# A graph layer on one core: edge groups merged in pairs, eight adds to the table without a wait between

### What is the reference?

```python
# x: 50000 x 256, edge_attr: 12500 x 256, dst sorted, every W block 256 x 256
aggr = segment_sum(edge_attr, dst, num_segments=50000)
h = relu(concat([x, aggr], -1) @ W1 + b1)
h = relu(h @ W2 + b2)
out = layernorm(x + h @ W3 + b3)        # over the last axis, eps 1e-5
```

### What does the change do?

The 24 whole groups are taken as 12 pairs of 1024 edges. The first group of a pair (n odd) gets, besides its own merge, the matching edges of the second: `count_cross` makes four 128 x 512 masks that compare the second group's targets with the first group's, and `merge` multiplies the second group's high and low parts by them into the same sums. The counts of these matches are added to the second group's own, so that a target which the first group has covered sends the second group's edge to a spare row; the spare rows are doubled to 1024. As no two of the pair's adds meet in a table row, the second group's four adds no longer wait for the first's. The sums lie in four buffers instead of two, in the space of `y`, which the second phase uses later. The short group's adds go over 112 lanes instead of 106, the further lanes with sums of zero. Loads and preparation of the second group of a pair move to other units.

```diff
+        def sums_of(n):
+            return y[:, n // 2 % 2, n % 2, :, :]
...
             for n in range(GROUPS + 1):
                 P, J = group_shape(n)
+                if n == 0:
+                    P = add_lanes
+                    pool.wait_ge(tail_set, 2)
                 pool.wait_ge(own_known, n + 1)
                 pool.wait_ge(sums_copied, n + 1)
-                reached(pool, added, 16 * subs_ahead(n))
+                if n and not wide(n - 1):
+                    pool.wait_ge(added, 16 * subs_ahead(n))
...
+            def count_cross(n, subs):
+                for last in [m for m in range(n) if wide(m)][-1:]:
+                    dve.wait_ge(transposed, unit_of_group(last) + 1)
+                for j in subs:
+                    chunk = group_id(n + 1) * SUB + j
+                    nc.vector.tensor_scalar(
+                        cross[:, j, :], dst_row[:, n % E_RING, :], dst_f[:, chunk:chunk + 1], None,
+                        ALU.is_equal, ALU.add, accum_out=n_cross[:, j:j + 1]).then_inc(cross_done, 1)
...
+                for group in range(1, GROUPS, 2):
+                    ahead = unit_of_group(group) - u.c
+                    if ahead == 5:
+                        same_of(group, range(SUB - 1))
+                    if ahead == 4:
+                        same_of(group, range(SUB - 1, SUB))
+                        low_edges(group)
+                        own_rows(group)
+                    if ahead == 3 and wide(group):
+                        count_cross(group, range(0, SUB // 2))
+                    if ahead == 2:
+                        low_edges(group + 1)
+                        if wide(group):
+                            count_cross(group, range(SUB // 2, SUB))
+                    if ahead == 1:
+                        same_of(group + 1, range(SUB - 1))
+                    if ahead == 0:
+                        same_of(group + 1, range(SUB - 1, SUB))
+                        own_rows(group + 1)
...
             def merge(v, n):
...
-                pe.wait_ge(e_split, n + 1)
+                pe.wait_ge(e_split, n + (2 if wide(n) else 1))
                 pe.wait_ge(same_done, subs_ahead(n + 1))
+                if wide(n):
+                    pe.wait_ge(cross_done, SUB * wide_ahead(n + 1))
...
+                    if wide(n):
+                        for j in range(SUB):
+                            for e in (e_hi, e_lo):
+                                nc.tensor.matmul(to, e[:, (n + 1) % 2, j, cols], cross[:, j, :],
+                                                 start=j == 0 and e is e_hi, stop=False)
```

More of the change, by code:

```diff
@@ L102, in bass_gnn_residual_norm @@
     CLEAR0 = KEPT * STEP
-    assert CLEAR0 + CLEARS * CLEAR >= nodes + SUB * LANES
+    assert CLEAR0 + CLEARS * CLEAR >= nodes + 2 * SUB * LANES and GROUPS % 2 == 0
+    add_lanes = -(-edge_lanes // 16) * 16
     assert KEPT % RING == 0 and (A_LOOP[1] - A_LOOP[0]) % RING == 0
@@ L150, in group_at, with wide, wide_ahead, unit_of_group @@
         return None
+    def wide(n):
+        return n % 2 == 1
+    def wide_ahead(n):
+        return sum(wide(m) for m in range(n))
+    def unit_of_group(n):
+        return units.index(("group", n))
     def group_id(n):
@@ L227, in bass_gnn_residual_norm @@
         upto = sb("upto", [LANES, SUB + 1, LANES])
-        spare = sb("spare", [LANES, SUB])
-        spare_i = sb("spare_i", [LANES, SUB], INT32)
+        spare = sb("spare", [LANES, 2 * SUB])
+        spare_i = sb("spare_i", [LANES, 2 * SUB], INT32)
         xin = sb("xin", [LANES, 2, 2, SUB, D])
@@ L261, in bass_gnn_residual_norm @@
         own_shift = sb("own_shift", [LANES, SUB])
-        sums = sb("sums", [LANES, 2, SUB, D])
+        cross = sb("cross", [LANES, SUB, STEP], FP32R)
+        n_cross = sb("n_cross", [LANES, SUB])
+        n_all = sb("n_all", [LANES, SUB])
         vT = [ctx.enter_context(nc.psum_tensor(f"vT{n}", [LANES, KD, STEP], FP32)) for n in range(2)]
@@ L295, in bass_gnn_residual_norm @@
             sem("same_done"), sem("own_shift_done"), sem("own_known"))
+        cross_done, all_known, tail_set = sem("cross_done"), sem("all_known"), sem("tail_set")
         z_summed, xb3_done = sem("z_summed"), sem("xb3_done")
@@ L476, in phase1 @@
                     load_later()
[L477 to L482, removed]
+                for group in range(GROUPS + 1 - E_RING):
+                    at = (FIRST_GROUP - 2 if group == 0 else unit_of_group(group) - 1 if group % 2
+                          else unit_of_group(group - 1) + 1)
+                    if u.c == at:
+                        sp.wait_ge(e_split, group + 1)
+                        sp.wait_ge(same_done, subs_ahead(group + 1))
+                        if wide(group):
+                            sp.wait_ge(cross_done, SUB * wide_ahead(group + 1))
+                        load_group(group + E_RING)
             run_phase1(sp, phase1)
@@ L531, in _ @@
             nc.gpsimd.memset(eps[:, :], EPS).then_inc(constants, 1)
-            nc.gpsimd.iota(spare_i[:, :], pattern=[[LANES, SUB]], base=nodes, channel_multiplier=1
+            nc.gpsimd.iota(spare_i[:, :], pattern=[[LANES, 2 * SUB]], base=nodes, channel_multiplier=1
                            ).then_inc(constants, 1)
@@ L548, in _ @@
                 [LANES, CLEAR_SUB, D])).then_inc(fresh_set, 1)
+            nc.gpsimd.tensor_copy(own_i[:, LINES:CHUNKS], spare_i[:, 0:TAIL_SUB]).then_inc(tail_set, 1)
+            nc.gpsimd.memset(sums_of(0)[:, 0:TAIL_SUB, :], 0.0).then_inc(tail_set, 1)
             pool.wait_ge(cleared, 16 * CLEARS)
@@ L560, in _ @@
                     nc.gpsimd.indirect_dma_start(
-                        out=table[:, :], in_=sums[0:P, n % 2, j, :], in_offset=None,
+                        out=table[:, :], in_=sums_of(n)[0:P, j, :], in_offset=None,
                         out_offset=bass.IndirectOffsetOnAxis(ap=own_i[0:P, chunk:chunk + 1], axis=0),
@@ L607, in phase1 @@
                     reached(act, rows_done, done.count(plus=1))
-                    reached(act, added, 16 * subs_ahead(group - 1) if group > 1 else 0)
-                    nc.scalar.copy(sums[0:P, group % 2, 0:J, :], acc[done.slot(2)][0:P, 0:J, :]
+                    if group == 0:
+                        act.wait_ge(tail_set, 2)
+                    if group >= 4:
+                        last = group - 4
+                        act.wait_ge(added, 16 * subs_ahead(last + (2 if wide(last) else 1)))
+                    nc.scalar.copy(sums_of(group)[0:P, 0:J, :], acc[done.slot(2)][0:P, 0:J, :]
                                    ).then_inc(sums_copied, 1)
@@ L618, in phase1 @@
                     high_of(u + 1, *shape_at(u + 1), False)
-                group = group_at(u + 4)
-                if group is not None:
+                for group in range(GROUPS + 1):
+                    at = (FIRST_GROUP - 4 if group == 0 else unit_of_group(group) - 5 if group % 2
+                          else unit_of_group(group - 1) - 3)
+                    if u.c != at:
+                        continue
                     P, J = group_shape(group)
@@ L624, in phase1 @@
                     if group >= 2:
-                        act.wait_ge(transposed, units.index(("group", group - 2)) + 1)
+                        act.wait_ge(transposed, unit_of_group(group - 2) + 1)
                     nc.scalar.copy(e_hi[0:P, group % 2, 0:J, :], e_in[0:P, group % E_RING, 0:J, :]
@@ L706, in count_same, with same_of, low_edges @@
                         accum_out=n_upto[0:P, n % 2, j:j + 1]).then_inc(same_done, 1)
+            def same_of(n, subs):
+                dve.wait_ge(dst_row_loaded[n % E_RING], 16 * (n // E_RING + 1))
+                if n >= 2:
+                    dve.wait_ge(transposed, unit_of_group(n - 2) + 1)
+                count_same(n, subs)
+            def low_edges(n):
+                P, J = group_shape(n)
+                dve.wait_ge(e_high, n + 1)
+                nc.vector.tensor_tensor(
+                    e_lo[0:P, n % 2, 0:J, :], e_in[0:P, n % E_RING, 0:J, :],
+                    e_hi[0:P, n % 2, 0:J, :].bitcast(FP32), ALU.subtract).then_inc(e_split, 1)
+            def count_cross(n, subs):
[6 more added lines that the diff above has]
+                        ALU.is_equal, ALU.add, accum_out=n_cross[:, j:j + 1]).then_inc(cross_done, 1)
             def own_rows(n):
@@ L712, in own_rows @@
                 reached(dve, own_known, n)
+                counts = n_upto[0:P, n % 2, 0:J]
+                if n == 0:
+                    dve.wait_ge(tail_set, 1)
+                if n and wide(n - 1):
+                    dve.wait_ge(cross_done, SUB * wide_ahead(n))
+                    nc.vector.tensor_tensor(n_all[:, :], counts, n_cross[:, :], ALU.add
+                                            ).then_inc(all_known, 1)
+                    dve.wait_ge(all_known, wide_ahead(n))
+                    counts = n_all[:, :]
                 nc.vector.scalar_tensor_tensor(
```

(32 more changed lines are left out.)

### What did one profiled run look like?

The page is one execution under the profiler, slowest core; times in us unless marked ns, Lnnn a source line. Parts: engine busy times, 40 slices in busy tenths (PEclk is TensorE's granted clock), DMA queues, the critical chain, the costliest instruction groups (busy, mean ns, idle before and its releaser), DMA issues.

```text
span 1233.1 us, 24750 instructions
## 1 busy us (share of the span) xinstructions
PE 1167.8 (95%) x8456; PEld 1100.1 (89%) x8456; DVE 918.6 (74%) x1741; ACT 756.2 (61%) x1197; POOL 492.6 (40%) x250
## 2 busy tenths in 40 slices
PE   9999997988998989995999999999999999999995
PEld 9999997988988889994989999999998899999995
DVE  5666665744544545531899999999999999999996
ACT  2222222434444435442788888888888888888886
POOL 1000000144544445443134334333337767767762
PEclk9999998999989989996999999999999999999998
DMA  8999999879999789796365665656667777777874
GB/s 269 401 402 408 408 391 379 282 190 224 237 217 252 181 210 252 181 239 209 147 263 219 248 248 236 249 229 242 263 253 304 318 324 309 326 317 312 322 250 151
DMA packets 93665, 334.93 MB, mean 272 GB/s; under 512 B 11302, under 2 KB 37806, under 8 KB 65070
## 3 DMA queue, kind: packets, MB, share of 16 engines
q1 hardware_dynamic: 78058, 321.37, 69.7%
q0 software_dynamic: 15552, 12.82, 8.5%
HBM read 196.00 MB, written 138.14 MB: 271 GB/s over the span
## 4 chain that ended last, share of the span: by engine, by line
PE 65%; DMA 14%; POOL 8%; issue 7%; DVE 4%; ACT 1%; DVEq 0%; POOLq 0%; ACTq 0%; SPq 0%
PE acc L894 33%; PE acc L951 21%; DMA z_table<-sums,own_i 12%; PE vT L856 10%; POOL z_table L560 8%; DMA z_table<-zout 1%; DMA xin<-in_x_dram 1%; PE vT L872 1%; DVE y L802 1%; ACT v_hi L600 1%; DVE h_lo L831 1%; DVE stats L821 1%; DMA zin<-z_table 1%; DVE v_lo L690 1%; DVE v_lo L687 0%
## 5 line engine op out<-in xcount | busy, mean ns | idle before, releaser
L581 POOL TENSOR_TENSOR xin<-xin,bias 128x1024 f32<-128x1024 f32 (+1 forms) x98 | 235.0, 2429 | 325.3 <-DMA xin<-in_x_dram 325.3
L560 POOL DMA_INDIRECT z_table<-sums,own_i x98 | 157.1, 1603 | 390.0 <-issue 254.0
L690 DVE TENSOR_TENSOR v_lo<-vT,v_hi 128x1024 fp32r<-128x1024 f32 (+2 forms) x123 | 149.4, 1215 | 186.4 <-ACT v_hi L600 186.2
L600 ACT CAST v_hi<-vT 128x1024 fp32r<-128x1024 f32 (+2 forms) x123 | 124.5, 1012 | 182.7 <-PE vT L856 162.1
L653 ACT ACTIVATE y<-y,minus_mean,rstd 128x256 f32<-128x256 f32 (+1 forms) x392 | 203.4, 601 | 3.8 <-DVE minus_mean L812 3.8
L641 ACT ACTIVATE h_hi<-acc,bias 128x512 fp32r<-128x512 f32 (+1 forms) x196 | 134.9, 688 | 104.9 <-PE acc L951 99.6
L894 PE MATMUL acc<-hi_w1x,v_hi 128*128 128x256 f32 (+1 forms) x784 | 168.8, 297 | 23.1 <-DVE v_lo L690 23.0
L894 PE MATMUL acc<-hi_w,h_hi 128*128 128x256 f32 (+1 forms) x784 | 164.5, 291 | 1.4 <-DVE y L802 1.4
L894 PE MATMUL acc<-lo_w1x,v_hi 128*128 128x256 f32 (+1 forms) x784 | 162.4, 289 | 0.0
L894 PE MATMUL acc<-hi_w1x,v_lo 128*128 128x256 f32 (+1 forms) x784 | 161.6, 288 | 0.0
L894 PE MATMUL acc<-hi_w,h_lo 128*128 128x256 f32 (+1 forms) x784 | 156.8, 281 | 0.0
(11 more groups left out here) (71 smaller groups left out, 2163.2 us busy)
## 6 DMA issues: line engine op xcount, KB each, us to landing
xin<-in_x_dram SPq DMA_DIRECT2D x75, 1024.0 KB
out_dram<-y SPq DMA_DIRECT2D x48, 1024.0 KB, 3.9
zin<-z_table SPq DMA_DIRECT2D x47, 1024.0 KB, 4.8
z_table<-zout SPq DMA_DIRECT2D x28, 1024.0 KB, 10.4
z_table<-fresh SPq DMA_DIRECT2D x25, 896.0 KB, 12.2
xin<-in_x_dram SPq DMA_DIRECT2D x80, 256.0 KB
z_rest<-zout SPq DMA_DIRECT2D x80, 256.0 KB, 4.6
zout<-z_rest SPq DMA_DIRECT2D x20, 1024.0 KB, 6.7
```

The costliest lines, as they stand in the source:

```text
L560: nc.gpsimd.indirect_dma_start(out=table[:, :], in_=sums[0:P, n % 2, j, :], in_offset=None, out_offset=bass.IndirectOffsetOnAxis(ap=own_i[ ...
L581: nc.gpsimd.tensor_tensor(xin[0:P, half, t, :, :], xin[0:P, half, t, :, :], bias3[0:P, :].unsqueeze(1).to_broadcast([P, SUB, D]), ALU.add) ...
L600: nc.scalar.copy(to, of).then_inc(high, 1)
L690: nc.vector.tensor_tensor(to, of, hi, ALU.subtract).then_inc(split, 1)
```

### How long did it take before?

| | |
|---|---|
| median of 3 runs | 1240.61 us (1240.47 to 1244.3) |
| profiled execution, its own time | 1234.85 us |
| its span | 1233.1 us |
| TensorE busy | 1167.8 us, 95% |
| VectorE busy | 918.6 us, 74% |
| ScalarE busy | 756.2 us, 61% |
| GpSimd busy | 492.6 us, 40% |
| mean granted TensorE clock | 0.973 |
| indirect adds | 98, 239.5 to 555.7 us |

### What did the forecast say?

TensorE was to replace the adds as the pace: 558.5 - 27 - 10 + 44 + 26 = 591 us, where its second phase had started at 570; less 4, about 16 us more. Forecast 1256 us, 1234 to 1272 8 times in 10.

### Faster or slower?

The edit cost 3.4% of the run time.

The changed kernel takes 1279.34 us (median of 4 runs, 1277.21 to 1282.1), where the kernel before takes 1240.54 us in the same comparison: slower, ratio 1.0341, 95% interval 1.0292 to 1.0389.

The account below looks back on a forecast made before the run.

Parts of the forecast that it names:

- TensorE no longer idles for the adds: Group stretch of the first phase: TensorE's 27 us of idle between 215 and 558.5 us goes.
- TensorE's clock won back: Group stretch, where TensorE's granted clock was 0.96: perhaps 10 us to be won back.
- new matmuls: Group stretch: 12 x 16 added matmuls of 512 columns, starting 0.23 us apart, cost TensorE 44 us.
- new wait for masks and low half: Merge in each pair waits for VectorE's last two cross masks and next low half: about 2.2 us, 26 in all.
- clock lost after that wait: Group stretch: the prediction named no clock loss after the merge's new waits, only their 26 us.
- end of TensorE's first phase: TensorE was to end the first phase at 591 us, from 558.5 before.
- idle time between the phases: Before the second phase: adds land before TensorE is done, so its 11.4 us of idle goes.
- second phase: After the first phase: with a warm clock, some 4 us less.
- The forecast's other way: Group stretch: masks ready in time, without the 26 us, 1230 us; faster by over 0.3% was given 0.18.

### Why the prediction had the direction right and the size wrong

The forecast was 1256 us, 15 us slower; the kernel became 39 us slower, 1279 us.

**The main cause.** TensorE's own work and a new wait on it replace the adds as the pace of the group stretch. With the 192 new matmuls left out, TensorE ended the first phase 45.2 us earlier and the kernel took 1227 us; with the masks made one unit earlier and all work kept, it ended 35.3 us earlier and the kernel took 1242 us. Together they are 80 us, against some 41 us that the end of TensorE's waits for the adds gave back; no run has both out. The wait between the two fours of adds is off the path: with it put back the kernel took 1282.6 us, the same within the intervals. Whether it would count again with the masks early, no run shows.

The terms, for the profiled executions:

| step of the prediction | predicted, us | measured, us |
|---|---|---|
| TensorE no longer idles for the adds | -27 | -27.4 |
| TensorE's clock won back | -10 | -14.1 |
| new matmuls | +44 | +44.2 |
| new wait for masks and low half | +26 | +27.3 |
| clock lost after that wait | 0 | +10.1 |
| end of TensorE's first phase | +33 | +40.1 |
| idle time between the phases | -11.4 | -2.2 |
| second phase | -4 | +5.3 |

The clock's -14.1 is the busy time before, 316.1 us, less that of the kernel with early masks at full clock, 346.2, without its 12 x 16 x 0.23 = 44.2 us of new matmuls; left out, these took 45.2 us of busy time with them. 27.3 us is all of TensorE's idle time in the stretch; 26.5 of them are the masks. The stretches compared differ by up to 8 matmuls at their edges, about 1 us in either clock term. The forecast's own terms add up to 17.6 us more, where it gave 16 and then 15; the profiled executions lie 43.1 apart. Of the missing 25.5 us the clock is 6.0 (10.1 lost, less 4.1 more won back), the idle time between the phases 9.2, the second phase 9.3.

**What held.** That TensorE, not the adds, sets the pace afterwards; the price of the matmuls; the wait, its place and its size: 2.2 us a pair, VectorE making the last masks behind `v_lo`. The forecast's other way, masks ready in time and 1230 us, came out at 1242 us when they were made one unit earlier: 9.3 us of idle time between the phases stayed there too.

**First step that failed, in order of time: the clock.** The forecast let TensorE win back 10 us of low clock and gave the new waits no price but their length. But five of the twelve waits of 2.2 us were followed by a run of matmuls of 512 columns 0.43 us apart instead of 0.22, at a granted clock of 0.50 in the one read closely, and pairs with such a run took some 29.8 us instead of 28.2. The Trainium skill, in "TensorE: Matmul & The Clock Gate", section "Wait — 56ns, not 53.3ns?", has 426.7 ns for 512 columns at the low level and about 216 ns at the high one; the 0.43 us here agrees, and the 0.22 to 0.23 us lie up to 0.015 us above the other figure. With the waits gone and all work kept, the granted clock of the stretch was 1.00 instead of 0.98 and 10.1 us of busy time went with them; with the new matmuls gone and the waits kept it stayed at 0.98.

**Second step that failed: the idle time between the phases.** The forecast took all 11.4 us off, since the adds land before TensorE is done. They did: the last was issued at 580.9 us, TensorE ended at 598.6. But the adds were only a part of that idle time. In the kernel before, the last tile's store had left SyncE at 560.4 us and the adds held the table's first load until 563.7, 3.2 us; then the load took 6.3 us to land. In the changed kernel it left at 600.45, right behind the last tile's store, without a wait for adds, and took 7.3 us. So 3.2 us went, 1.05 came back, and 9.2 us stayed. With the load put ahead of that store it left 4 us earlier, took 9.1 us to land, and 6.0 us were left.

**Third step that failed: the second phase.** The forecast took 4 us off it for a warm clock; it took 5.3 us more. The 4 us were there at its start: from TensorE's first transpose to the first sum on VectorE (`y`) it took 17.0 us (624.83 - 607.84) instead of 20.8 (590.81 - 570.01). TensorE's granted clock over that piece was 0.92 instead of 0.69. At the 85th of the 98 such sums 2.9 us of it were left, and at the 92nd 1.1. Then one VectorE instruction, `minus_mean` at 1231.8 us, took 6.68 us, and the next products waited 4.6 us for VectorE behind it. The execution with early masks has such an instruction too, and its second phase takes 671.4 us. Those with the adds' wait back, without the new matmuls and with the early table load do not have it; their second phases take 665.1, 663.0 and 663.0 us, the kernel before 663.1. All these are one profiled execution each, and whether the other executions of the changed kernel have the long instruction is not shown. The profiles are 43 us apart and the medians 38.8 because the profiled execution of the kernel before lies 5.7 us below its median and that of the changed kernel 1.3 us. What eats the warm start before the long instruction, and in the other executions, was not settled.

### What carries over to other kernels?

When a wait is removed from the chain that sets the pace, sum the next engine's whole period, with the work that the change itself adds to it, before counting the gain: here an add chain of about 25.5 us a pair (first adds of the first and the last whole group at 256.7 and 550.1 us) gave way to 28.2 to 29.8 us of TensorE. An operand made one unit ahead of its reader, behind that unit's own work, is late in every round; made a unit earlier with the same work, it was worth 37 us here. Before a gap between two phases is put down to one wait, read from the trace how long that wait alone holds the next load, what stands ahead of the load in its queue, and how long it takes to land: here the adds held 3.2 of 11.4 us.

### What was not expected of the hardware?

A gap of 2.2 us in TensorE's work was followed, five times out of twelve, by a run at half clock: 12 gaps with 26.5 us of waiting went with another 10.1 us of busy time. What decides which gaps are followed by it stays open. And a VectorE instruction over 128 x 4 elements, 0.16 us at its shortest, took 6.68 us once in the profiled execution of the changed kernel and 6.81 us in that of the kernel with early masks:

```profile
1231.78 6.68 DVE L890 SCALAR_TENSOR_TENSOR minus_mean<-mean_var,rstd 128x4 f32<-128x4 f32 x1
```

In the three other variants its longest was 2.1 to 2.4 us. What holds it up stays open.
